# Two attention steps of the second batch moved into the end of the first batch, with x1 turned in another bank

## The edit

- The second batch's turned input (`a_turn_x`) moves from behind step 35 to behind step 32 of the first batch, its first query from the very end to behind step 33. Its steps 0 and 1 (`next1`, `next2`: logits, maxima, exponentials, and the second head's query) run behind steps 35 and 37. Value tiles 0 and 1 of the second batch stand between the last pieces of the first.
- The list `both` begins at step 2, with value tiles 2 and 3. The places of all later steps among the pieces of stage B stay.
- x1 is turned inside `YA` instead of a `TP` bank, so the second batch's value and gate products take `YB` first and `YA` second, and the first use of `YA` waits for `x1_added`.
- `TP` uses are numbered once through both batches, on plain semaphores. The rule of alternation and the wait two places back are as before.

```diff
-NORM_AFTER = (21, 22, 28, 29, 30, 31, 35)
+NORM_AFTER = (21, 22, 28, 29, 30, 31, 32, 33)
+EARLY_AT = (35, 37)
...
-        both, s = step(0), 1
+        EARLY = 2
+        both, s = [(w, 0) for i in range(EARLY) for w in VALUES[max(i, 1) * VALUES_PER_STEP:(i + 1) * VALUES_PER_STEP]], EARLY
...
-            one_a += [(w, 1) for w, at in zip((*NORM, "a_turn_x"), NORM_AFTER) if at == s]
-        one_a += [("a_epi1", 0), ("a_epi2", 0), ("x1_stats", 0), ("a_query", 1), ("x1_norm", 0)]
+            one_a += [(w, 1) for w, at in zip((*NORM, "a_turn_x", "a_query"), NORM_AFTER) if at == s]
+            one_a += [(w, EARLY_AT.index(s)) for w in ("next1", "next2") if s in EARLY_AT]
+        one_a += [("a_epi1", 0), (VALUES[0], 1), ("a_epi2", 0), ("x1_stats", 0), (VALUES[1], 1), ("x1_norm", 0)]
...
         def pro_bank(use, a):
-            return ((YA, YB) if a else (H1, H2))[pro_uses[use] % 2]
+            return ((YB, YA) if a else (H1, H2))[pro_uses[use] % 2]
...
             def tp_fill(use, a):
-                j = tp[a][use]
-                q = tp_free[j % 2]
-                if j >= 2 or a:
-                    pe.wait_ge(q.sem, q.now(a, j // 2) if j >= 2 else q.before(a))
+                j = tp[use, a]
+                if j >= 2:
+                    pe.wait_ge(tp_free[j % 2], j // 2)
                 return TP[j % 2]
...
-                elif a:
-                    if j == 0:
-                        pe.wait_ge(yaT_ready.sem, yaT_ready.before(a))
+                elif a and j == 1:
+                    pe.wait_ge(x1_added, a)
...
                     if h == 0 and m == 0 and a:
-                        pe.wait_ge(pro_read[0].sem, pro_read[0].now(a, n_pro))
+                        pe.wait_ge(pro_read[1].sem, pro_read[1].now(a, n_pro))
...
             def a_epi2(a):
                 pe.wait_ge(yaT_ready.sem, yaT_ready.now(a, 1))
-                turn(lambda t: yaT[:, t * P:(t + 1) * P], "x1", a)
+                for t in range(NT):
+                    ins = pe.transpose(YA[:, t * P:(t + 1) * P], yaT[:, t * P:(t + 1) * P], ident[:])
+                ins.then_inc(x1_turned, 1)
...
+                    elif kind == "next1":
+                        a1(n, a + 1)
                     elif kind == "a2":
                         a2(n, a)
+                    elif kind == "next2":
+                        a2(n, a + 1)
...
             def a_epi2(a):
-                dve.wait_ge(*tp_ready("x1", a))
+                dve.wait_ge(x1_turned, a + 1)
...
-                dve.tensor_tensor(x1.rearrange("p t d -> p (t d)"), tp_bank("x1", a)[:], xres.rearrange("p t d -> p (t d)"),
-                                  ALU.add).then_inc(tp_sem("x1", a), 1)
+                dve.tensor_tensor(x1.rearrange("p t d -> p (t d)"), YA[:], xres.rearrange("p t d -> p (t d)"),
+                                  ALU.add).then_inc(x1_added, 1)
```

More of the change, by code:

```diff
@@ L187, in program @@
         assert not any(unit_part(part) for part in unit_parts)
-        def bank_uses(a):
-            lg_uses, tp_uses = [], []
-            order = [w for w in one_a if w[0] in ("a1", "a2") or w[1] == 0] if a == 0 else [("a_turn_x", 0), ("a_query", 0)] + both
+        tp_uses = []
+        for first, order in ((0, one_a), (1, both)):
             for kind, i in order:
+                a = first + (i if kind in ("a_turn_x", "a_query", "a_turn_q") else 0)
                 if kind == "a_turn_x":
-                    tp_uses.append("xnT")
+                    tp_uses.append(("xnT", a))
                 elif kind == "a_query":
-                    tp_uses.append("gt0")
+                    tp_uses.append(("gt0", a))
                 elif kind == "a_turn_q":
[L199 to L202, removed]
+                    tp_uses.append(("xqT", a))
+                elif kind in ("a1", "next1"):
+                    a = first + (kind == "next1")
                     if i % NT == 0 and i // NT + 1 < NH:
-                        tp_uses.append(f"gt{i // NT + 1}")
+                        tp_uses.append((f"gt{i // NT + 1}", a))
                     if 0 <= i - HQ_AT < len(FT):
-                        tp_uses.append(f"hqT{i - HQ_AT}")
+                        tp_uses.append((f"hqT{i - HQ_AT}", a))
                 elif kind == "a2" and T_LAG <= i < NSTEP + T_LAG:
[L208 to L214, removed]
+                    tp_uses.append((f"pt{i - T_LAG}", first))
+        n_lg = NSTEP
+        lg = [{f"s{i}": i for i in range(NSTEP)}] * NB
+        tp = {use: i for i, use in enumerate(tp_uses)}
+        assert len(tp) == len(tp_uses) and EARLY <= T_LAG
         tp_of_splits = ["xnT"] + [f"gt{h}" for h in range(NH)]
@@ L257, in tp_bank, with tp_all @@
         def tp_bank(use, a):
-            return TP[tp[a][use] % 2]
+            return TP[tp[use, a] % 2]
         def tp_ready(use, a):
-            j = tp[a][use]
-            return tp_full[j % 2].sem, tp_full[j % 2].now(a, j // 2 + 1)
+            return tp_full[tp[use, a] % 2], tp[use, a] // 2 + 1
         def tp_sem(use, a):
-            return tp_free[tp[a][use] % 2].sem
+            return tp_free[tp[use, a] % 2]
         def tp_done(use, a):
-            return tp_free[tp[a][use] % 2].now(a, tp[a][use] // 2 + 1)
+            return tp[use, a] // 2 + 1
+        def tp_all(i):
+            return len(range(i, len(tp), 2))
         def late(b, k):
@@ L323, in program @@
         xq_ready = Sem("xq_ready", 1)
-        tp_full = [Sem(f"tp_full{i}", n_tp // 2) for i in range(2)]
-        tp_free = [Sem(f"tp_free{i}", n_tp // 2) for i in range(2)]
+        tp_full, tp_free = ([plain(f"{n}{i}") for i in range(2)] for n in ("tp_full", "tp_free"))
+        x1_turned, x1_added = plain("x1_turned"), plain("x1_added")
         pro_full = Sem("pro_full", 2 * n_pro)
@@ L709, in walk @@
                         fp4_rounded(j, xq_all, qm_x, qs_x, inp_dve, inp_pool, a + n, xq_ready)
+                    elif kind == "next2":
+                        if n >= 1 and divided_by_pool(n - 1, a + 1):
+                            divide(n - 1, a + 1)
                     elif kind == "a2":
@@ L806, in a_turn_q @@
                 if a:
-                    act.wait_ge(tp_sem("x1", a - 1), tp_done("x1", a - 1))
+                    act.wait_ge(x1_added, a)
                 act.wait_ge(x_loaded.sem, x_loaded.now(a, 16))
@@ L835, in a1 @@
                         act.wait_ge(pv_done.sem, pv_done.now(a, h - 1))
+                    elif t == 0 and a:
+                        act.wait_ge(pv_done.sem, pv_done.now(a - 1, NH - 1 + h))
                     from_tp(f"pt{p}", PT[:, h % 2, :, t * P:(t + 1) * P], a, lambda q: q[:].rearrange("p (m n) -> p m n", m=NT))
@@ L1252, in m2 @@
                     if k == 0:
-                        pe.wait_ge(pro_read[1].sem, pro_read[1].now(LAST, n_pro))
+                        pe.wait_ge(pro_read[0].sem, pro_read[0].now(LAST, n_pro))
                     pe.wait_ge(free, count)
@@ L1263, in late_w2 @@
                 if j < 2:
-                    pe.wait_ge(tp_free[j].sem, tp_free[j].now(LAST, tp_free[j].per))
+                    pe.wait_ge(tp_free[j], tp_all(j))
                 else:
@@ L1584, in x1_stats @@
             def x1_stats(b, c):
-                dve.wait_ge(tp_sem("x1", b), tp_done("x1", b))
+                dve.wait_ge(x1_added, b + 1)
                 stats(x1, stat_b, mom_b, var_sb_b, c, var_b)
@@ L1809, in walk @@
                         a2(n, a, ca)
+                    elif kind == "next2":
+                        a2(n, a + 1, None)
                     elif kind == "a_epi1":
```

## The computation

```python
xn = _layernorm(x)
x = x + attn(xn) + ffn_fp4(xn)          # 8 heads; the sum is called x1 in the kernel
xn = _layernorm(x)                       # xn2
x = x + state_space(xn) + experts(xn)    # state_space normalises xn once more (zn)

def attn(x):
    Q = einsum('bnd,hdk->bhnk', x, proj_q); K = einsum('bmd,dk->bmk', x, proj_k)
    V = einsum('bmd,dv->bmv', x, proj_v)
    weights = softmax(einsum('bhnk,bmk->bhnm', Q, K), axis=-1)
    return einsum('bhnv,hdv->bnd', einsum('bhnm,bmv->bhnv', weights, V), proj_o)
```

## The kernel as it stood

| | |
|---|---|
| time, 3 runs | 438.04 us median (437.48 to 438.55) |
| profiled execution | 437.83 us, span of the slowest core 436.0 us |
| TensorE busy | 328.9 us, 75% |
| VectorE busy | 356.1 us, 82% |
| ScalarE busy | 217.6 us, 50% |
| GpSimd busy | 177.6 us, 41% |
| chain that ended last | VectorE 39%, TensorE 27%, "issue" 16% |
| first batch's stage A alone | up to about 125 us of the span |

### One profiled run, no edit

The page is one execution under the profiler, slowest core; times in us unless marked ns, Lnnn a source line. Parts: engine busy times, 40 slices in busy tenths (PEclk is TensorE's granted clock), DMA queues, the critical chain, the costliest instruction groups (busy, mean ns, idle before and its releaser), DMA issues.

```text
span 436.0 us, 3819 instructions; the slowest of 8 cores (432.6 to 436.0 us)
## 1 busy us (share of the span) xinstructions
PE 328.9 (75%) x1131; PEld 183.7 (42%) x1131; DVE 356.1 (82%) x537; ACT 217.6 (50%) x402; POOL 177.6 (41%) x131
## 2 busy tenths in 40 slices
PE   0888899888979869787898878913268647788776
PEld 0655566455457445444554443410223222233234
DVE  2399256867166777999998999999888899999996
ACT  1367667577238668663865666311035433433430
POOL 2038221488022014364221322251330967677771
PEclk9999999999969969996999999868569969999999
DMA  7900000000000000532534456522006375445200
GB/s 208 315 1 3 24 0 2 0 2 1 0 2 2 0 0 9 106 110 49 83 81 78 82 62 98 110 59 48 0 2 149 107 185 150 115 102 124 65 1 25
DMA packets 14661, 27.88 MB, mean 64 GB/s; under 512 B 1824, under 2 KB 3168, under 8 KB 14256
## 3 DMA queue, kind: packets, MB, share of 16 engines
q1 hardware_dynamic: 13584, 26.96, 27.0%
q10 hardware_dynamic: 1056, 0.67, 0.5%
HBM read 26.94 MB, written 0.69 MB: 63 GB/s over the span
## 4 chain that ended last, share of the span: by engine, by line
DVE 39%; PE 27%; issue 16%; POOL 7%; ACT 5%; DMA 5%; DVEq 0%; SPq 0%; POOLq 0%; ACTq 0%
DVE hst L1715 12%; PE bank L1154 6%; DVE hst L1726 4%; PE bank L1077 4%; PE bank L1069 3%; PE bank L1071 3%; PE bank L1070 3%; DVE m_g L1672 3%; POOL xs L677 3%; DMA BCs<-rows 3%; DVE xs L1707 2%; DVE neg_max L1522 2%; DMA VO<-in_attn_o 2%; PE bank L1116 2%; DVE hst L1576 1%
## 5 line engine op out<-in xcount | busy, mean ns | idle before, releaser
L677 POOL TENSOR_TENSOR xs<-xs,hst 128x512 f32<-128x512 f32 x32 | 41.7, 1302 | 105.8 <-DVE hst L1726 105.8
L1154 PE MATMUL bank<-PT,VO 128*128 128x512 f32 x128 | 66.6, 610 | 2.5 <-ACT PT L792 2.5
L1522 DVE TENSOR_REDUCE neg_max<-bank 128x1 f32<-128x512 f32 x64 | 43.8, 685 | 19.8 <-PE bank L1071 19.1
L840 ACT ACTIVATE Pb<-bank,neg_max 128x512 f32<-128x512 f32 x64 | 44.3, 691 | 29.5 <-DVE neg_max L1522 29.5
L665 POOL TENSOR_TENSOR Pb<-Pb,rsum 128x512 f32<-128x512 f32 x22 | 27.8, 1266 | 59.2 <-DVE rsum L1527 59.2
L1077 PE MATMUL bank<-ident,Pb 128*128 128x128 f32 x256 | 39.9, 279 | 15.1 <-DVE GT_lo L1488 12.0
L1069 PE MATMUL bank<-xnT_hi,GT_hi 128*128 128x512 f32 x64 | 43.9, 686 | 4.7 <-ACT Pb L840 3.1
L1077 PEld LDWEIGHTS bank<-ident,Pb 128*128 128x128 f32 x256 | 31.9, 145 | 33.3 <-issue 26.3
L1715 DVE TENSOR_TENSOR_SCAN hst<-dA,dBx 128x1024 f32<-128x1024 f32 x16 | 42.1, 2631 | 0.0
L792 ACT ACTIVATE PT<-bank 128x512 f32<-128x512 f32 x64 | 38.1, 596 | 5.5 <-PE bank L1077 5.3
L1715 DVE TENSOR_TENSOR_SCAN hst<-bank,dBx 128x1024 f32<-128x1024 f32 x16 | 36.4, 2277 | 0.0
(11 more groups left out here) (236 smaller groups left out, 723.6 us busy)
## 6 DMA issues: line engine op xcount, KB each, us to landing
BCs<-rows SPq DMA_DIRECT2D x26, 512.0 KB, 6.3
Pb<-rows SPq DMA_DIRECT2D x6, 512.0 KB, 5.1
wB<-rows SPq DMA_DIRECT2D x8, 256.0 KB, 5.0
PT<-rows SPq DMA_DIRECT2D x8, 256.0 KB, 6.7
W1T<-in_W SPq DMA_DIRECT2D x1, 1024.0 KB, 8.9
W2T<-in_W SPq DMA_DIRECT2D x1, 1024.0 KB, 12.0
W3T<-in_W SPq DMA_DIRECT2D x1, 1024.0 KB, 14.0
VO<-in_attn_q SPq DMA_DIRECT2D x1, 576.0 KB, 6.7
```

The source lines that it names most:

```text
L677: pool.tensor_tensor(y[:, 1, :], y[:, 1, :], hst[:, k % 2, 1, :], ALU.add).then_inc(y_added.sem, 1)
L840: act.activation(Pb[:, p % 4, :], lg_bank(f"s{p}", a)[:], ACT.Exp, bias=neg_max[:, p % 4:p % 4 + 1], accum_out=psum_row[:, p % 4:p % 4 + 1 ...
L1154: ins = pe.matmul(YA[:], VO[:, m, h * P:(h + 1) * P], PT[:, h % 2, m, :], start=(h == 0 and m == 0), stop=(h == NH - 1 and m == NT - 1))
L1522: dve.tensor_reduce(neg_max[:, s % 4:s % 4 + 1], lg_bank(f"s{s}", a)[:], AX.X, ALU.max, negate=True).then_inc(max_ready.sem, 1)
```

## Timing with the edit

Slower: a run takes 0.81% more time than it did.

The changed kernel takes 441.76 us (median; from 440.98 us), the kernel before 437.92 us beside it: 3.8 us longer, ratio 1.0081 with a 95% interval of 1.0060 to 1.0101. One of its four runs, at 453.16 us with one die at a lower clock, is left out of the ratio.

A forecast was written before the change was run, and what follows sets the result against it. TensorE was taken to limit the first batch's tail, with the path over x1 to stage B behind it. 2.8 + 2.5 - 3.0 = 2.3 us later at zn, plus 0.4 us for the clock, gave 440.7 us, range 437.4 to 443.2.

The forecast's parts named there:

- The tail is full, so products moved into it delay the first batch's sum: First batch's tail, TensorE busy 14.68 of 15 us: two added queries and two logit tiles, four split products, cost 2.8 us.
- Turned tiles alternate between two banks: First batch's tail: TensorE waits for ScalarE's copies before turning weight tiles 30 and 31, about 1.3 and 1.2 us.
- Value tile 0 hides under VectorE's copy of the sum: End of the first batch's tail: value tile 0 should hide under that copy; no time was added for it.
- With the maximum and the query remainder gone from between the two normalisations, 2.97 us come back: Path over x1 to stage B: second statistics start at 124.82 instead of 127.79 us, a gain of 2.97 us.
- the rest of this path: Remaining path over x1 to zn and stage B: claimed untouched by the change, its remaining steps keeping their places.
- A low clock behind zn, 0.4 us: Behind zn: TensorE idles waiting for zn, so a low-clock stretch may fall on the path; 0.4 us added.
- The delay at zn carries through to the end: From zn to the kernel's end: the 2.3 us delay carries through, as the order behind it is unchanged.
- the term for the clock: The 0.4 us added because a low-clock stretch of TensorE may fall behind zn, where its work is on the path.

## Review

### Why the prediction was right, and where a step missed

The kernel became 3.8 us slower (441.76 us against 437.92 beside it, ratio 1.0081, 1.0060 to 1.0101). The main cause is two new stands (idle waits) of TensorE in the first batch's tail, 2.5 us, and, behind a third one of 2.24 us at zn, TensorE's lower clock on the path into stage B, 1.6 to 3.2 us up to the first input product. With ScalarE made to copy the weight tile first, the kernel took 438.78 us; with the pause ahead of zn filled by nine extra products it took 439.08; with both, 437.18. The kernel before took 437.68 beside these three. The moved products themselves (2.8 us) are paid back by the shorter path between the two normalisations. Times "after the marker" below count, on each core, from the last copy of the turned fp4 tiles, which both kernels do before anything differs.

1. *The tail is full, so products moved into it delay the first batch's sum; four split products, 2.8 us.* Right. In the tail each split product (three matmuls) cost three thirds of 0.23 us, and with the two stands taken away the sum still came 3.2 us later than before (14.86 against 11.64 us after the marker). 2.8 us are the products, 0.2 us a wait for the remainder of the turned input, and 0.2 us the first matmul behind that wait, which took 0.47 us instead of 0.23.

2. *Turned tiles alternate between two banks, so the next weight tile waits until ScalarE has copied first the turned input, or the query, and then the tile two places back; 2.5 us in all.* Right in mechanism and size. The trace showed 1.27 and 1.26 us, and changing only ScalarE's order brought the sum 2.47 us forward on every core. The four turns behind each stand also took 0.63 us instead of 0.44, which the forecast left out; with these 0.4 us the products and the stands make up the 5.7 us by which the sum came later in the changed kernel. The Trainium skill, "TensorE: Matmul & The Clock Gate", section "Architectural detail: the array is 16× 32×32, not 1× 128×128", says that ScalarE and VectorE take their instructions strictly first in, first out. The trace agrees: the weight tile was turned by 109.32 us, and ScalarE, idle for 1.27 us, began its copy only at 111.15 us, behind that of the turned input.

3. *Value tile 0 hides under VectorE's copy of the sum.* Right: from that copy to the add of x1 are 1.44 us in both kernels.

4. *With the maximum and the query remainder gone from between the two normalisations, 2.97 us come back.* Nearly right: 2.84 us (from the add of x1 to the second statistics 7.63 us before, 4.79 us after). A second gain was missed. The forecast took the rest of this path as untouched, but from those statistics to the turn of zn are 5.7 us before and 4.9 us after. The normalisation to zn took 2.04 us on every core, where it had taken 2.2 to 2.8 us. Before, the next step's maximum stood ahead of it on five cores (on core 1 it then took 2.59 us); on the other three it began straight behind its root, as now, but took 2.8 us. On core 1 GpSimd worked beside it for 2.0 us before and for 1.2 us after; whether that is why was not tried. With this gain the delay at zn was 2.0 to 2.1 us on seven cores and 1.8 us on one, where 2.3 us were forecast.

5. *A low clock behind zn, 0.4 us.* This is the step that missed, by its size. TensorE now stood 2.24 us ahead of zn, and on all eight cores the products behind it ran at the lower level. From the turn of zn to the first input product, 4.35 us before, are 5.9 us where the low stretch was short and 7.3 to 7.5 us where it was long: 1.6 to 3.2 us more. The kernel before has a low stretch too, granted clock 0.52 from 123.5 to 129 us, but off the path: the three cores with the short one turn zn at 26.4 us after the marker, the five with the long one at 26.4 to 26.7, since zn is made by VectorE and GpSimd. The change moved the low stretch from a place where it cost at most 0.3 us to one where it cost up to 3 us. With nine extra products in the pause the clock stayed full on all eight cores, and those 4.35 us were back. The Trainium skill, in the page "TensorE: Matmul & The Clock Gate", section "Part 1: The HAM clock gate (the "warmup" mystery)", names two levels, 1.2 and 2.4 GHz, by how busy the engine has been. The trace agrees on the two, with thirds of a split product at 0.43 us behind the pause and at 0.23 us elsewhere.

6. *The delay at zn carries through to the end.* Right on core 1, the slowest, and in the mean over the cores. With the clock's cost, what reached the first scan was 3.5 us (difference of the medians over the cores), and the last scan of core 1 kept its distance; single cores scatter, by 0.2 to 5.6 us at the last scan. On core 1 part of the clock's cost was recovered on the way: its delay is 5.3 us from the marker at the first input product, 4.3 us ahead of VectorE's two skip products and 3.25 us at the first scan. In the first part lies a later stretch at low clock, which was 3.4 us long where it had been 6.8 us. In the second, the skip products took 0.88 us together where they had taken 1.92 us, and GpSimd started beside them near their end and not near their start (183.52 against 182.98 us; before, 178.53 against 178.15 us). That these two are the reasons was not tried. The other cores recovered at most 0.8 us there, and two of them lost 0.2 and 1.0 us.

So the direction and the mechanism of the waits were right, and the time (440.7 us forecast, 441.76 measured) came out within 1.1 us partly by luck: the term for the clock was too small by 1.2 to 2.8 us, and gains that the forecast did not have, 0.8 us at zn and, on core 1, 2 us between the first input product and the first scan, covered part of that.

The moved steps were not a bad idea in themselves. x1 turned in the attention's own bank with the new numbering, and nothing moved, took 437.82 us against 437.68; the steps moved and both costs removed took 437.18 us, ratio 0.9982 (0.9970 to 0.9994). But the free gain is small, since the path over the border runs through x1, and what was put ahead of x1 in the full tail (3.2 us) ate most of what left the path behind it (3.6 us).

### What to carry to other kernels

When a piece is slotted into a software pipeline that alternates two banks, write down the order of the engine that empties the banks as well as that of the one that fills them: putting the new piece between the two halves of a step, instead of behind it, brought the sum 2.47 us forward, saved about 3 us of the whole, and changed nothing in TensorE's own order. An idle slot in front of a batch is a gain only if what fills it does not stand ahead of the value that the slot waits for. And after moving matmuls out of a stretch, look at TensorE's granted clock behind the new pause, and ask whether that work is on the path.

### What the runs showed of the hardware that had not been expected

- Nine useless products in a pause of 2.24 us made the kernel faster, 439.08 us (437.68 for the kernel before beside it) against 441.76 (437.92): TensorE kept its full clock behind the pause on all eight cores, where it had lost it on all eight.
- The same pause does not bring the same clock on all cores. With the weight tile copied first, all eight cores stood ahead of zn alike and reached it within 0.02 us of each other after the marker; three then ran at low clock (0.54 over 7.5 us on core 2), five at full. In the changed kernel, with 2.5 us more of idle time in its tail, all eight fell.
- In the changed kernel the low stretch came in a short size (five cores) and a long one (three), 1.4 to 1.6 us apart in what they cost on the path.
